# The y and V projections of a fused attention and FFN layer, computed as seven block products

## The diff under test

The product y = A x and the product V are each cut into 2 x 2 blocks and computed with seven block products P1 to P7. Both take the four quarters of the normalised x as operands (left or right half of the features, left or right half of the 512 columns) and four differences or sums of quarters, which VectorE forms once for a sub-block (`xsum`, in `xs`). The seven operands of A and of W_v are formed once at the start (`weight_sum`, in `wa7` and `wv7`). A sub-block has four groups s of seven products: two for y, where a product is two halves of a bank with four matmuls of 256 columns each, and two for V, with four matmuls of 512 columns. ScalarE copies P1, P5 and P6 out, further products are added to the same banks, VectorE adds the rest to the copies, and ScalarE copies the fourth quarter. x normalised is now in f16 and in one buffer instead of two.

The side work is placed anew: one piece of rounding, absolute sums, squares, the addition of the normalised x to x and the folds stands in each step of the group loop or behind one of the products. The two clamps of VectorE on a weight unit become one Sign on ScalarE. The statistics of the first FFN block are formed by 16 matmuls for each half instead of folds on VectorE and 2 matmuls. The layer's middle result is written over the buffer of x and stored in four pieces. Staging buffers for the weight units go from three to two, and their output buffers from two to one.

```diff
+                    e.dma_start(chunk_cols(xmid, i, c), xmo[i % 2][:, 2 * c:2 * c + 2, 0:SUB]).then_inc(s_xm[c], 16)
...
+                if j == 0:
+                    for bank, src in ((psm, xb[t]), (stsq, fsq)):
+                        for d in range(DC):
+                            mm = e.matmul(bank[:], oneM[:], src[:, d, :], start=(d == 0), stop=(d == DC - 1))
...
+            def hm(P, G):
+                i, s = divmod(G, 4)
+                bank = {2: pb[2], 3: pb[3], 5: pb[3]}.get(P, pb[G % 2])
+                if s == 0:
+                    if P in (1, 2, 4):
+                        e.wait_ge(s_xn, i + 1)
+                    else:
+                        e.wait_ge(s_xs, 4 * i + {5: 1, 6: 2, 3: 3, 7: 4}[P])
+                if G == 0 and P in (4, 5, 6, 7):
+                    e.wait_ge(s_aT[P], 4)
+                if G == 2:
+                    if P == 1:
+                        e.wait_ge(s_w["wv"], 64)
+                    if P in (4, 5, 6, 7):
+                        e.wait_ge(s_vT[P], 1)
+                if P == 1:
+                    if s >= 2:
+                        e.wait_ge(s_b21, G - 1)
+                    elif i >= 1:
+                        e.wait_ge(s_res, 8 * i - 3 + 3 * s)
+                elif P == 2:
+                    if s >= 1:
+                        e.wait_ge(s_b11, G)
+                    elif i >= 1:
+                        e.wait_ge(s_res, 8 * i - 2)
+                elif P == 5:
+                    if s >= 1:
+                        e.wait_ge(s_b12, G)
+                    elif i >= 1:
+                        e.wait_ge(s_res, 8 * i - 1)
+                elif P == 6:
+                    e.wait_ge(s_n1, G + 1)
+                elif P == 3:
+                    e.wait_ge(s_n5, G + 1)
+                elif P == 7:
+                    e.wait_ge(s_nU, G + 1)
+                else:
+                    e.wait_ge(s_b22, G + 1)
+                first = P in (1, 2, 5)
+                if s < 2:
+                    for j in (0, 1):
+                        for kc in range(4):
+                            mm = e.matmul(bank[:, j * HALF:(j + 1) * HALF],
+                                          wa7[:, OP[P], kc, (2 * s + j) * 128:(2 * s + j + 1) * 128], xq(P, kc, 0, HALF),
+                                          start=(first and j == 0 and kc == 0), stop=(kc == 3), skip_group_check=True)
+                else:
+                    for kc in range(4):
+                        mm = e.matmul(bank[:], xq(P, kc, (s - 2) * 128, 128), wv7[:, OP[P], kc, :],
+                                      start=(first and kc == 0), stop=(kc == 3), skip_group_check=True)
+                mm.then_inc(s_m[P], 1)
...
-                for do in range(DC):
-                    if do >= 4:
-                        e.wait_ge(s_pe, 8 * i + do - 3)
-                    elif i >= 1:
-                        e.wait_ge(s_res, 8 * i - 3 + do)
-                    for kc in range(DC):
-                        mm = e.matmul(pb[do % 4][:], wa[:, kc, do * 128:(do + 1) * 128], xn[:, kc, :],
-                                      start=(kc == 0), stop=(kc == DC - 1))
-                    mm.then_inc(s_p, 1)
-                if i == 0:
-                    e.wait_ge(s_w["wv"], 16)
-                for do in range(DC):
-                    if do >= 4:
-                        e.wait_ge(s_ve, 8 * i + do - 3)
-                    else:
-                        e.wait_ge(s_pe, 8 * i + do + 5)
-                    for kc in range(DC):
-                        mm = e.matmul(pb[do % 4][:], xn[:, kc, (do // 2) * 128:(do // 2 + 1) * 128],
-                                      wvs[:, kc, (do % 2) * 512:(do % 2 + 1) * 512],
-                                      start=(kc == 0), stop=(kc == DC - 1))
-                    mm.then_inc(s_v, 1)
-                if i == nsub - 2:
-                    fstats(0, 0)
-                e.wait_ge(s_pe, 8 * (i + 1))
-                if i >= 1:
-                    e.wait_ge(s_go, 8 * i)
+                for s in range(4):
+                    G = 4 * i + s
+                    hm(1, G)
+                    if s:
+                        hm(7, G - 1)
+                    hm(5, G)
+                    hm(2, G)
+                    if s:
+                        hm(4, G - 1)
+                    hm(6, G)
+                    hm(3, G)
+                    if i == nsub - 1 and s == 0:
+                        fstats(0, 0)
+                hm(7, G)
                 for grp in range(4):
                     for kc in range(DC):
                         mm = e.matmul(pv[0][:, grp * 128:(grp + 1) * 128], xn[:, kc, grp * 128:(grp + 1) * 128],
                                       qs[:, kc, grp * 128:(grp + 1) * 128],
                                       start=(kc == 0), stop=(kc == DC - 1))
                 mm.then_inc(s_S, 1)
+                hm(4, G)
...
+            def sign_unit(u):
+                k = NUNIT + u
+                e.wait_ge(s_rnd, u + 1)
+                if u >= 1:
+                    e.wait_ge(s_wst, 16 * u)
+                e.activation(wt[:, 0:4 * BL], stg[k % 2][:], AF.Sign, bias=nrcol[:], scale=1.0).then_inc(s_t0, 1)
...
+            def near(G, which):
+                if which == "21":
+                    e.wait_ge(s_m[4], G + 1)
+                    e.copy(quad(G, "21"), like(G, pb[G % 2])).then_inc(s_b21, 1)
+                    return
+                P, s_free, bank, dst, s_done = {"1": (1, s_b11, pb[G % 2], t11, s_n1), "5": (5, s_b22, pb[3], t22, s_n5),
+                                                "U": (6, s_b12, pb[G % 2], t12, s_nU)}[which]
+                e.wait_ge(s_m[P], G + 1)
+                if G >= 1:
+                    e.wait_ge(s_free, G)
+                e.copy(dst[:], bank[:]).then_inc(s_done, 1)
...
+                for s in range(4):
+                    G = 4 * i + s
+                    near(G, "1")
+                    if s == 0 and len(tq) > 0:
                         round_unit(tq[0])
-                    if do == 1 and len(aq) > 0:
+                    if s == 2 and len(tq) > 1:
+                        round_unit(tq[1])
+                    if s == 2 and len(aq) > 0:
                         abs_sum(aq[0])
-                    if do == 4 and len(aq) > 1:
+                    if s == 3 and nxt:
+                        squares1(i + 1, (1,))
+                    if last and s == 1:
+                        means(0, 0)
+                    if last and s == 2:
+                        rows_ln(0, 0)
+                    if last and s == 3:
+                        fsquares(0, 1, (0,))
+                    near(G, "5")
+                    if s >= 1:
+                        near(G - 1, "21")
+                    near(G, "U")
+                    if last and s == 2:
+                        rows_exp(0, 0)
+                    if s == 0 and len(tq) > 0:
+                        sign_unit(tq[0])
+                    if s == 2 and len(tq) > 1:
+                        sign_unit(tq[1])
+                    if s == 2 - (len(tq) > 0) and nxt:
+                        squares1(i + 1, (0,))
+                    if s == 3 and len(aq) > 1:
                         abs_sum(aq[1])
-                    if do == 5 and last2:
-                        squares1(i + 1)
-                if len(tq) > 1:
-                    round_unit(tq[1])
-                if len(aq) > 2:
-                    abs_sum(aq[2])
-                for do in range(DC):
-                    e.wait_ge(s_v, 8 * i + do + 1)
-                    e.copy(vs[:, do // 2, (do % 2) * 512:(do % 2 + 1) * 512], pb[do % 4][:]).then_inc(s_ve, 1)
-                    if do == 1 and len(aq) > 3:
-                        abs_sum(aq[3])
-                    if do == 1 and last2:
-                        fsquares(0, 0)
-                    if do == 3 and i + 1 < nsub and not last2:
-                        squares1(i + 1)
-                    if do == 6 and len(tq) > 2:
-                        round_unit(tq[2])
-                    if do == 6 and len(aq) > 4:
-                        abs_sum(aq[4])
-                if last2:
-                    means(0, 0)
-                    fsquares(0, 1)
+                    if last2 and s == 3:
+                        fsquares(0, 0, (0,))
+                near(G, "21")
...
+            def xsum(j, k):
+                A11, A12 = xn[:, 0:4, 0:HALF], xn[:, 4:8, 0:HALF]
+                A21, A22 = xn[:, 0:4, HALF:SUB], xn[:, 4:8, HALF:SUB]
+                if k == 0:
+                    e.wait_ge(s_xn, j + 1)
+                    if j >= 1:
+                        e.wait_ge(s_m[4], 4 * j)
+                elif k in (1, 2):
+                    e.wait_ge(s_xs, 4 * j + k)
+                in0, in1, op = ((A21, A22, ALU.add), (xs[:, 0, :, :], A11, ALU.subtract),
+                                (A12, xs[:, 1, :, :], ALU.subtract), (A11, A21, ALU.subtract))[k]
+                e.tensor_tensor(xs[:, k, :, :], in0, in1, op).then_inc(s_xs, 1)
+
```

(89 more changed lines are left out.)

578 lines of the change are left out of this document (319 added, 259 removed).

## The program it belongs to

```python
def attn(x):                                # x is already layer-normalised; D = 1024
    Q, K, V = x @ W_q.T, x @ W_k.T, x @ W_v.T
    mask = where(diff >= 0, decay ** diff, 0)        # inside chunks of 32 rows
    S = (Qc @ Kc.T) * mask                           # per chunk
    O = S @ Vc
    return (sigmoid(x @ W_g.T) * O) @ W_o.T + x
def ffn(x):                                 # weights rounded to -1, 0, 1; hidden size 4096
    return gelu(x @ tern(W1).T + b1) @ tern(W2).T + b2
x = x + attn(layernorm(x))
x = x + ffn(layernorm(x))
```

## Baseline

| what | value |
|---|---|
| three timed runs | 2603.89, 2675.64, 3009.96 us |
| the profiled execution, its own time | 2603.64 us |
| span of its slowest core | 2601.8 us (the eight: 2598.6 to 2601.8) |
| TensorE matmul busy | 2551.1 us, 98% |
| VectorE busy | 1661.9 us, 64% |
| ScalarE busy | 1258.3 us, 48% |
| DMA | 127 GB/s mean |
| chain that ended last | 95% TensorE |

### Profiler output for the unedited kernel

One profiled execution on the slowest core, in us unless ns is written; L12 is line 12 of the kernel. 1 busy time (PEld: TensorE's weight loads), 2 busy tenths in 40 slices (PEclk: granted clock), 3 DMA queues, 4 the chain that ended last, 5 costly groups with the idle time before them and its releaser, 6 DMA issues.

```text
span 2601.8 us, 41242 instructions; the slowest of 8 cores (2598.6 to 2601.8 us)
## 1 busy us (share of the span) xinstructions
PE 2551.1 (98%) x12486; PEld 1170.7 (45%) x12486; DVE 1661.9 (64%) x2284; ACT 1258.3 (48%) x1811; POOL 81.6 (3%) x123
## 2 busy tenths in 40 slices
PE   5999999999999999999999999999999999999998
PEld 2444444444444444444444444444444444444443
DVE  2555456777777775667667657657657657657544
ACT  2355554454444453653653653653653653653542
POOL 1000000000000000000000000000000000000000
PEclk8999999999999999999999999999999999999999
DMA  9565544565555522334434433423423423423322
GB/s 184 131 186 181 165 160 128 144 163 142 142 154 155 130 64 75 115 94 136 128 94 132 132 93 128 137 87 128 143 87 128 143 87 124 147 87 121 118 87 93
DMA packets 108420, 329.96 MB, mean 127 GB/s; under 512 B 8626, under 2 KB 25266, under 8 KB 100018
## 3 DMA queue, kind: packets, MB, share of 16 engines
q1 hardware_dynamic: 80706, 235.06, 29.7%
q0 software_dynamic: 27504, 92.28, 13.4%
HBM read 272.78 MB, written 65.01 MB: 130 GB/s over the span
## 4 chain that ended last, share of the span: by engine, by line
PE 95%; DMA 1%; DVE 1%; issue 1%; ACT 1%; POOL 0%; DVEq 0%; ACTq 0%; POOLq 0%
PE pb L594 28%; PE pv L563 13%; PE pb L521 9%; PE pb L458 8%; PE psm L563 8%; PE stsq L563 8%; PE pb L493 8%; PE pb L469 8%; DMA prep<-wk_n 1%; PE pv L508 1%; PE pv L480 1%; PE pb L424 1%; DVE ff L971 0%; DVE ffold L981 0%; DMA xr<-xmid 0%
## 5 line engine op out<-in xcount | busy, mean ns | idle before, releaser
L594 PE MATMUL pb<-hop,wur 128*128 128x512 bf16 x3584 | 788.6, 379 | 1.4 <-DVE acc L1219 1.3
L594 PEld LDWEIGHTS pb<-hop,wur 128*128 128x128 fp8e4 x3584 | 350.3, 98 | 425.8 <-issue 8.3
L563 PE MATMUL pv<-xop,wur 128*128 128x512 f16 x1536 | 386.2, 379 | 1.2 <-DVE t L1158 0.2
L563 PE MATMUL psm<-xop,wur 128*128 128x512 f16 x1024 | 262.6, 379 | 1.3 <-ACT t L873 1.1
L563 PE MATMUL stsq<-xop,wur 128*128 128x512 f16 x1024 | 262.8, 379 | 0.0
L493 PE MATMUL pb<-xns,wgs 128*128 128x512 bf16 x1024 | 240.9, 381 | 0.0
L563 PEld LDWEIGHTS pv<-xop,wur 128*128 128x128 fp8e4 x1536 | 146.2, 97 | 189.2 <-issue 21.1
L458 PE MATMUL pb<-xns,wa 128*128 128x512 bf16 x1024 | 225.3, 381 | 1.8 <-ACT wa L733 0.9
L521 PE MATMUL pb<-qs,wos 128*128 128x512 bf16 x1024 | 226.4, 379 | 0.2 <-DVE qs L1115 0.2
L469 PE MATMUL pb<-wvs,xns 128*128 128x512 bf16 x1024 | 223.6, 379 | 0.0
L1181 DVE TENSOR_TENSOR hop<-hop,h 128x512 bf16<-128x512 bf16 x128 | 54.4, 425 | 220.3 <-ACT h L816 220.3
(11 more groups left out here) (126 smaller groups left out, 2907.0 us busy)
## 6 DMA issues: line engine op xcount, KB each, us to landing
wur<-wq SPq DMA_DIRECT2D x256, 448.0 KB, 4.1
stg<-wu_t SPq DMA_DIRECT2D x64, 1024.0 KB, 6.6
xf<-x_t SPq DMA_DIRECT2D x64, 512.0 KB, 4.8
out_t<-acc POOLq DMA_DIRECT2D x31, 1024.0 KB, 7.2
xmid<-xmo SPq DMA_DIRECT2D x16, 1024.0 KB, 11.3
xr<-xmid POOLq DMA_DIRECT2D x32, 512.0 KB, 6.9
wq<-wt POOLq DMA_DIRECT2D x32, 448.0 KB, 7.5
xb<-xmid POOLq DMA_DIRECT2D x7, 2048.0 KB, 22.4
```

Of the source, the lines that this page charges most:

```text
L563: mm = e.matmul(bank[:], w[:, OP[P], kc, :], xop[:, OP[P], kc, :], start=(P in (1, 2, 5) and kc == 0), stop=(kc == 3), skip_group_check=True)
L594: mm = e.matmul(bank[:], wur[unit_2(q, k // 4) % RING][:, OP[P], k % 4, :], hop[:, k, OP[P], :], start=(P in (1, 2, 5) and k == 0), stop=( ...
```

## Measured

The kernel now needs 1.8% more time.

The change made the kernel slower: 1.0182 times the time of the kernel before, 95% interval 1.0168 to 1.0196. In microseconds that is 2648.1 to 2653.9 against 2603.4 to 2604.0; executions in which the four cores of one die ran at a clearly lower clock are left out of both. The profiled execution took 2650.2 us, and its slowest core spans 2648.6 us (the eight: 2631.8 to 2648.6).

What follows compares the result with a forecast made beforehand. The prediction took TensorE to bound the kernel where the change acts: 2603.6 us, less 56 for the products, plus 6 for statistics, 8 for waits, 4 at the start and 2 into the FFN stage, gave 2568 us, range 2550 to 2606.

Steps and rivals of the forecast that it cites:

- The saving of the products: In y and V on TensorE: seven products for eight remove an eighth of 449 us, 56 us.
- matmuls of 256 columns: In the y products: 256 columns go at about half of the 0.22 us of 512, with no loss there.
- the allowance for waits: TensorE waits in the sub-blocks, with a slack of only 1 to 2 us: 0.5 us for each, 8 us in all.
- the rounding of 2.1 us: On ScalarE between two copies: it leaves TensorE a slack of only 1 to 2 us.
- VectorE's load: VectorE in a sub-block: at most 51.8 us, less the second clamp, of 54.5 us; very full, but spread.
- the strongest way to a slower kernel: Rounding VectorE falls behind bank reads; list order costs TensorE 5 us and more per sub-block: 2648 us; over 2% slower: 0.07.
- an operand sum: On VectorE: four sums, each half the elements of the scaling that took 2.29 us, 4.6 us together.
- The start and the end: Weight sums and first wait for V's operands cost about 4 us, the way into the FFN stage 2 us.
- the statistics matmuls: Statistics of the first FFN block: 28 added matmuls of 0.22 us, 6 us.

## Looking back

### Why the prediction was wrong

The change computes y = A x and V with seven block products for eight and places VectorE's and ScalarE's side work anew. The prediction was 2568 us, 1.4% faster, with 2606 us as its upper bound. The kernel took about 2650 us, 1.8% slower.

**The main cause: two waits for buffers on ScalarE, which held up copies and gates that TensorE needed, and not the arithmetic.** In the first, ScalarE's step on a weight unit (a Sign, which makes the three values) waits for the DMA that stores the unit before; in the second, the first sigmoid of a sub-block waits for VectorE to read the squares, which lie in the same bytes as the gates. The seven products saved 50 us of TensorE's time, and the waits cost 68 us in the phases where they lie (45.1 and 22.5 us on the slowest core). With only the order of the side work changed, so that ScalarE's waits fell from 45.1 to 1.9 us and from 77.8 to 26.3 us, the same seven products in the same buffers ran at 0.9942 (0.9924 to 0.9960) of the kernel before, against 1.0182 for the change as made.

**The saving of the products** was put at 449 / 8 = 56 us, with matmuls of 256 columns at half the time of 512. It was 50.2 us. A run of eight y matmuls starts 0.873 us after the last, so 109.2 ns each and 218.3 ns for two, where one of 512 columns took 215.9 ns: about 2 us of the 6. About 1 us more is that 449 us were busy time with overlaps and slower stretches in it, where 16 times 27.63 us from start to start are 442 us. The rest was not taken apart. The mechanism was right, and the size was 6 us too large. The Trainium skill, in "TensorE: Matmul & The Clock Gate", section "Wait — 56ns, not 53.3ns?", gives columns over 2.4 GHz plus 2.5 ns for a matmul, an estimate of 109.2 ns for 256 columns; the trace agrees. The weight load in front of each, 98 ns, stays hidden.

**The step that failed is the allowance for waits: "I allow 0.5 us for each sub-block, 8 us in all".** The waits cost 6.4 us in each of seven sub-blocks and 1.5 us in each of fifteen, 68 us in all. I had looked for such waits only between the copies of one group, where the rounding of 2.1 us does cost TensorE 0.72 us in each of the sub-blocks 7 to 13, close to what was foreseen. I had not followed the buffers. The diff states both: the output buffers of the weight units go from two to one, and gates and squares get the same offset. Each puts a wait for another engine or a DMA into ScalarE's list. The first could be seen in the kernel before: VectorE's first clamp of a unit already waited 25.8 us in all for the stores, up to 4.8 us at a time, with two buffers. It cost TensorE nothing there, and I left it out when the Sign on ScalarE took the clamp's place.

The first wait is as long as what is left of a 3.8 to 7.5 us store. In the changed kernel the subtractions of the last unit of a sub-block stood at the end of VectorE's list and were done at 559.4 us, and the Sign of the next unit came up on ScalarE at 560.8 us, 1.4 us later, with a store of 7.5 us between them. Sign 2.0 us, subtractions 1.8 us and a store of up to 7.5 us make 11.3 us for a unit, an estimate by which four of them fit into a sub-block of 58 us if they stand at even distances. With the units moved apart so that ScalarE waited only 2.9 us in all for stores, and the folds left alone, the kernel gained 34 us (1.0050, 1.0029 to 1.0072). A first way of moving them apart left 35.8 us of these waits, one of them now at the end of the gates, where TensorE needs what stands behind it, and gained nothing (1.0197, 1.0166 to 1.0227). The second wait is for five fold steps, 5.1 us, with a table load of 1.3 us behind it, ahead of the first gate; with three of the steps taken earlier the kernel gained 20 us (1.0107, 1.0073 to 1.0141), 14 us by the cores 4 to 7 alone. All of these runs kept the single output buffer, the shared bytes and the Sign on ScalarE, so what is shown is the cost of the waits at their places; how the first divides between the lost buffer and the other engine stays open.

**VectorE's load**, at most 51.8 of 54.5 us, together with the order of the lists, was named as the strongest way to a slower kernel: 5 us and more of waiting in every sub-block, 2648 us. The measured 2650 us lie next to that figure by luck. The order of the lists did make TensorE wait, but 6.4 us in seven sub-blocks and 1.5 us in fifteen, and for ScalarE's buffers; the load did not. With 70 us of VectorE's work left out (the additions of the normalised x to x) the ratio was still 1.0165 (1.0139 to 1.0191). The load was also put too high: an operand sum has 1024 elements for each partition, a quarter and not half of the 4096 of the scaling, and takes 0.69 us, not the 1.15 us of the prediction, and a rounding sub-block of the kernel in which both waits were moved away has VectorE busy for 46.6 us.

**The start and the end** were put at 4 and 2 us, and the statistics matmuls at 6 us, together 12. They were 2.7 + 4.3 us at the start, 6.8 us on the way into the FFN stage with the statistics in it, and 2.2 us in the FFN stage, 16 us in all. That is close. Two terms were not in the sum. The W_o product took 9.5 us more, mostly because VectorE's variance step now stands ahead of the last gated product (0.47 us in each sub-block). The threshold step took 4.1 us more on the slowest core and 1.0 us more on another (core 6); no run took it apart.

### What to carry to other kernels

When a change takes memory for itself, list every tensor that lost a buffer or got a neighbour in the same bytes, and price each as a wait: the time until the last reader or the store is done, minus the time until the new writer comes up in its engine's list. A wait in an in-order list costs whatever stands behind it, so a 2 us side instruction that waits for a DMA belongs where nothing urgent follows, and periodic work on one buffer belongs at even distances. When a wait is moved, look at the phases and not only at the total: here the first move took 4 us from one phase, put 4 us into another, and looked like a failed theory. And when an instruction changes its engine, its waits go with it: ask what stands behind it there.

### What the runs showed of the hardware

TensorE's clock fell after most of the long waits. Windows of 0.9 us behind the 4.22 us wait of sub-block 8 in the changed kernel:

```profile
core 0: us, PE busy (x), PEclk, DMA share, GB/s
570.00:570.90 0.90, 0.84 (x8) 1.00 0.85 164
570.90:571.80 0.90, 0.90 (x7) 0.59 0.63 209
571.80:572.70 0.90, 0.90 (x5) 0.50 0.93 382
572.70:573.60 0.90, 0.68 (x2) 0.50 1.03 410
573.60:574.50 0.90, 0.90 (x4) 0.51 0.66 143
574.50:575.40 0.90, 0.90 (x9) 1.00 0.97 197
```

The granted clock is 1.00 (2.4 GHz) for the first matmuls, then 0.50 (1.2 GHz) until 574.5 us, although TensorE works again. On this core it fell within or just behind five of the seven waits of 2.8 to 4.3 us in the sub-blocks 7 to 13, and not behind those of 2.76 us (at 699 us) and 3.68 us (at 829 us). So such a wait can be paid a second time: the 16 matmuls behind it took 2.64 us, where 16 of the same line took 1.91 us at 563.93. The Trainium skill, in "TensorE: Matmul & The Clock Gate", section "What's actually happening", has these two levels, full behind activity and half behind idleness, which the rows agree with. Over the whole span the mean granted clock is 0.989 against 0.995 before, on the slowest cores. By 2648.6 x 0.989 and 0.995 that is an estimate of at most 16 us of full-clock work (TensorE was idle in part of these stretches), which is contained in the phases above and not in addition to them. With the side work in the better order it is 0.994 to 0.995 again.
